# Group averages of a preactivated convolution: bf16 matmuls on three parts made by GpSimd in place of fp32 matmuls

## The chip, the cores and the metric

The kernel runs on one core of a Trainium2 chip. The metric is the device time of one execution in microseconds. The kernel before takes 1545.76 us, the median of three runs (1544.26 to 1546.04).

## The reference

The input is x of 32 images, 192 channels, 56 x 56, fp32. The output is x plus a 3 x 3 convolution (192 to 192 channels, padding 1) of the group-normalized x: 32 groups of 6 channels, mean and variance over a group's 6 x 56 x 56 values.

```python
def _gn(v, G=32, eps=1e-5):
    g = v.reshape(B_, G, C_ // G, H_, W_)
    m = jnp.mean(g, axis=(2, 3, 4), keepdims=True)
    s = jnp.var(g, axis=(2, 3, 4), keepdims=True)
    return ((g - m) / jnp.sqrt(s + eps)).reshape(v.shape)

x = x + conv3x3(_gn(x), weight) + bias
```

## The kernel before

**Tiles.** Images are taken in 16 pairs. A pair is three tiles on 128 partitions: A and B hold the first 128 channels of its first and second image, R the remaining 64 channels of both, 64 partitions each. Two pairs are in SBUF at a time (`par`). The rows of an image go in four steps j = 0 to 3 of 16, 12, 16 and 12 output rows. The convolution is done by a transform over four output rows (six points). VectorE makes differences and the six points (`differences`, `quads`, `transform`), ScalarE scales them by 1/deviation to fp16 (`high`, line 463), VectorE makes the fp16 remainder (`low`, line 618), the R part is copied into stacked tiles `st` by DMAs, and TensorE makes the products (line 341) in three stages of two points each, in the order A, B, R within a stage. A unit (one stage of one tile) is 28 matmuls or, for R, 28 pairs that run side by side. ScalarE copies each unit out of PSUM (`copy_stage`, line 475); VectorE puts the rows together (`halve`, `rows`, lines 626 and 641 to 644) and adds x and bias (`add_x`, line 652). SyncE stores the rows, and once the last rows of a pair are stored, it loads the pair that follows into the same place (lines 226 and 231).

**What overlaps.** During step j TensorE multiplies step j, VectorE prepares step j + 1 and finishes step j - 1. A unit's copy needs TensorE's products, and TensorE's next stage of the same tile needs that copy.

**Statistics.** While a pair is multiplied, ScalarE makes the statistics of the next pair p between its copies, in an order written out by hand: `sum_x` for A behind step 0, for B and R in step 1 (line 394; each waits for the load of its tile, and what follows in ScalarE's queue waits with it), then `split_means` (lines 401 and 404), the sums of squares (line 410) for A at the end of step 1, for B in step 2 ahead of the copy of unit (0, B), `centre` behind that copy, the sum of squares for R and `split_spreads` (line 442) behind the copy of (0, R) and `high` of A, ahead of the copy of (1, A).

**Averages.** A group's six channels lie on six partitions, so the average over a group is a matmul with a 128 x 128 matrix that holds 1/6 where two channels share a group. There are four such matrices, as a group can lie across tiles A and R. `average(0)` (line 313) averages the means and `average(1)` the spreads (sum of squares about a channel's own mean, plus what the group's mean adds). Each is four fp32 matmuls with two columns; in the trace they are eight passes. They stand in TensorE's queue in step 2: the first ahead of unit (0, B), the second ahead of unit (1, R). `centre` (lines 416 to 430) takes the mean out of PSUM. `deviation` (lines 452 and 456) takes the variance and its square root, between the copies of (1, B) and (1, R). `inverse` (lines 563 to 570, four dependent instructions of three elements on VectorE) refines 1/deviation; its steps lie in step 2 among `halve`, `differences` and `quads`. `high` for the next pair's first step, at the end of step 3, needs it.

**ScalarE's queue in step 2** around the change: copy (1, A), copy (1, B), `deviation`, copy (1, R), `high` of B, copy (2, A) and on. VectorE's queue in step 2: `low` of B (needs `high` of B), `halve` of B, inverse 1 and 2, `halve` of R, inverse 3, `differences` and `quads` for R of the next pair, inverse 4; then step 3 begins with `transform` of R.

GpSimd does nothing in this kernel but four memsets of constants at the start.

Of the kernel before, what the change touches and what calls it, by code (L numbers as in the profile page):

```python
# [44 lines left out]
BF16 = mybir.dt.bfloat16  # L45
I32 = mybir.dt.int32
ALU = mybir.AluOpType
ACT = mybir.ActivationFunctionType
AX = mybir.AxisListType

P = 128
IMAGES, CH, H, W = 32, 192, 56, 56
REST = CH - P
# [28 lines left out]
def group_matrices():  # L82

    a = np.arange(P) // PER_GROUP
    r = (P + np.arange(P) % REST) // PER_GROUP
    mats = [a[:, None] == a, r[:, None] == a, a[:, None] == r, r[:, None] == r]
    return (np.stack(mats, axis=1) / PER_GROUP).astype(np.float32)
# [5 lines left out]
def preact_conv(nc, x, w_cols, bias, matrices, identity, out):  # L93

    with ExitStack() as ctx:
        def sb(name, shape, dt=F32):
            return ctx.enter_context(nc.sbuf_tensor(name, shape, dt))

        def sem(name):
            return ctx.enter_context(nc.semaphore(name))  # L100
# [21 lines left out]
        mats = sb("mats", [P, 4, P])  # L122
# [56 lines left out]
        moments_out = sem("moments_out")  # L179
        centred = sem("centred")  # L180
        mean_ready = sem("mean_ready")
        spread_ready = sem("spread_ready")
        var_ready = sem("var_ready")
# [22 lines left out]
        SUMS, CENTRED = 10, 7  # L206
# [15 lines left out]
        def _(sp):  # L222
# [42 lines left out]
            sp.dma_start(mats[:], matrices).then_inc(const_loaded, 16)  # L265
# [41 lines left out]
        def _(pe):  # L307
            def average(rnd):

                src = (split_mean, split_spread)[rnd]  # L310
                for at, mats_ in ((slice(0, 2), (AA, RA)), (slice(2, 4), (AR, RR))):
                    for i, mat in enumerate(mats_):
                        mm = nc.tensor.matmul(ps[:, STAT + rnd, at], mats[:, mat], src[:, 2 * i:2 * i + 2],  # L313
                                              start=(i == 0), stop=(i == 1))
                mm.then_inc(moments_out, 1)
# [41 lines left out]
            pe.wait_ge(const_loaded, 64)  # L357
            pe.wait_ge(summed, 9)
            average(0)
            pe.wait_ge(spread_ready, 1)  # L360
            average(1)

            def body(n, last=False):
                for j in range(STEPS):
                    k = STEPS * n + j
                    for stage in range(STAGES):
                        for t in (A, B, R):
                            if stage == 0 and t != R:
                                pe.wait_ge(low_ready[t], k + 1)
                                pe.wait_ge(stacked[j % 2][t], STACK_INC * (2 * n + j // 2 + 1))  # L370
                            if (j, stage, t) == (2, 0, B) and not last:
                                pe.wait_ge(summed, SUMS * (n + 1) + 7)
                                average(0)
                            if (j, stage, t) == (2, 1, R) and not last:
                                pe.wait_ge(spread_ready, n + 2)
                                average(1)
                            if k == 0 and t == A:
                                pe.wait_ge(weights_ready, stage + 1)
                            pe.wait_ge(copied[t], STAGES * k + stage + 1)
                            stage_of_products(stage, t, j)  # L380
# [7 lines left out]
        def _(act):  # L388
# [23 lines left out]

            def centre(p, par):

                act.wait_ge(moments_out, 2 * p + 1)
                nc.scalar.mul(mean[:, 0:2], ps[:, STAT, 0:2], -1.0).then_inc(centred, 1)
                for i in (0, 1):
                    mine = slice(i * REST, (i + 1) * REST)
                    nc.scalar.mul(mean[mine, 2:3], ps[mine, STAT, 2 + i:3 + i], -1.0).then_inc(centred, 1)
                act.wait_ge(centred, CENTRED * p + 3)  # L420
# [7 lines left out]
                act.wait_ge(centred, CENTRED * p + 4)  # L428
# [17 lines left out]
            def deviation(p):  # L446

                act.wait_ge(moments_out, 2 * p + 2)
                for at, mine, col in ((slice(0, 2), slice(0, P), slice(0, 2)),
                                      (slice(2, 3), slice(0, REST), slice(2, 3)),  # L450
                                      (slice(2, 3), slice(REST, P), slice(3, 4))):
                    ins = nc.scalar.activation(ve[mine, at], ps[mine, STAT + 1, col], ACT.Identity,
                                               bias=eps[mine], scale=1.0 / (H * W))
                ins.then_inc(var_ready, 1)
                act.wait_ge(var_ready, p + 1)
                nc.scalar.activation(sd[:], ve[:], ACT.Sqrt).then_inc(sd_ready, 1)
# [37 lines left out]
            def body(m, first=False, last=False):  # L494
                for par in (0, 1):
                    final = last and par == 1
                    p, p_par = 2 * m + par + 1, 1 - par
                    for j in range(STEPS):
# [28 lines left out]
                        copy_stage(1, k, B, j)  # L527
                        if stats == 2:
                            deviation(p)
                        copy_stage(1, k, R, j)  # L530
# [12 lines left out]


        @block.vector
        def _(dve):
# [212 lines left out]
            def body(m, first=False, last=False):  # L759
                for par in (0, 1):  # L760
                    final = last and par == 1
                    p = 2 * m + par + 1
                    for j in range(STEPS):
# [32 lines left out]
                        if stats:  # L796
                            inverse(p, 1)
                            inverse(p, 2)
                        halve(k, R, j)
                        if stats:  # L800
                            inverse(p, 3)
# [5 lines left out]
                        if stats:  # L807
                            inverse(p, 4)
# [26 lines left out]
```

## Time and profile before

| what | value |
|---|---|
| median of three runs | 1545.76 us |
| profiled execution, its time | 1543.59 us |
| its span | 1541.8 us |
| TensorE busy | 1480.2 us, 96%, 21776 matmuls |
| VectorE busy | 1369.0 us, 89% |
| ScalarE busy | 900.8 us, 58% |
| GpSimd busy | 0.2 us |
| granted TensorE clock in the profiled execution | 0.997 of full speed |
| DMA | 239.28 MB, 155 GB/s |

Busy time of TensorE counts pipelined matmuls by their modelled ends, so it says how seldom the engine has nothing in flight, not how near it is to its peak. The chain of work that ended last is followed back from the last instruction to what released it, and shows on which engine time was spent that nothing hid. In a timeline, an entry can hold several instructions (xN), and its time runs from the start of the first to the end of the last. Idle time in brackets is that of the engine just before the instruction, with what ended it.

### The profile page before, as it was taken

How to read it: one execution, taken by the hardware profiler on the slowest of the kernel's cores; microseconds unless marked ns; L12 is line 12 of the kernel's file. 1: busy time of each engine (PE TensorE's matmuls, PEld its weight loads, DVE VectorE, ACT ScalarE, POOL GpSimd, SP SyncE). 2: the span in 40 equal slices, each digit the busy share in tenths (PEclk: the TensorE clock that was granted, in tenths of full speed). 3: DMA queues.
4: the chain of work that ended last, by engine and by line, in shares of the span. 5: the costliest groups of instructions: out<-in, count | busy, mean ns of one | idle time of the engine just before them, and what ended most of it. 6: DMA issues, size and time to landing. Idle time of an engine off the chain costs nothing.

```text
span 1541.8 us, 49923 instructions
## 1 busy us (share of the span) xinstructions
PE 1480.2 (96%) x21776; PEld 1396.7 (91%) x21776; DVE 1369.0 (89%) x2804; ACT 900.8 (58%) x1362; POOL 0.2 (0%) x4
## 2 busy tenths in 40 slices
PE   1599999999999999999999999999999999999998
PEld 1499999999999999999999999999999999999997
DVE  7998989989898998989998898998989898898995
ACT  6275573936657385564846657384564846557442
POOL 0000000000000000000000000000000000000000
PEclk9999999999999999999999999999999999999999
DMA  6364736638375474736738375474826638374442
GB/s 179 74 198 124 211 100 183 191 84 254 92 212 136 121 215 123 218 93 201 183 85 245 94 209 137 129 217 113 239 73 201 181 85 244 96 217 128 130 102 92
DMA packets 77914, 239.28 MB, mean 155 GB/s; under 512 B 13696, under 2 KB 13824, under 8 KB 71552
## 3 DMA queue, kind: packets, MB, share of 16 engines
q1 hardware_dynamic: 77696, 236.10, 55.0%
q8 instruction: 170, 2.79, 0.8%
q14 instruction: 48, 0.39, 0.1%
HBM read 79.17 MB, written 77.07 MB: 101 GB/s over the span
## 4 chain that ended last, share of the span: by engine, by line
PE 61%; DVE 19%; DMA 8%; ACT 7%; issue 4%; SPq 0%; ACTq 0%; DVEq 0%
PE ps L341 59%; DMA xt<-x 7%; DVE va L618 3%; DVE xt L652 2%; ACT unread L410 2%; DVE diff L579 2%; DVE v L605 2%; ACT va L463 2%; PE ps L313 1%; DVE vr L618 1%; ACT unread L394 1%; DVE v L608 1%; DMA out<-xt 1%; DVE rest L626 1%; DVE v L610 1%
## 5 line engine op out<-in xcount | busy, mean ns | idle before, releaser
L341 PE MATMUL ps<-va,ua 128*128 128x224 f16 (+3 forms) x13824 | 1096.1, 249 | 22.9 <-DVE va L618 16.7
L341 PEld LDWEIGHTS ps<-va,ua 128*128 128x128 f16 (+1 forms) x13824 | 882.4, 102 | 95.1 <-issue 36.2
L475 ACT ACTIVATE prod<-ps,unscale 128x448 f32<-128x448 f32 (+1 forms) x576 | 329.9, 584 | 492.6 <-PE ps L341 491.1
L341 PE MATMUL ps<-st,ur 128*128 128x224 f16 (+3 forms) x4608 | 488.1, 248 | 0.4 <-issue 0.4
L341 PEld LDWEIGHTS ps<-st,ur 128*128 128x128 f16 (+1 forms) x4608 | 313.0, 102 | 3.7 <-issue 0.6
L618 DVE SCALAR_TENSOR_TENSOR va<-v,rstd,va 128x1008 f16<-128x1008 f32 (+1 forms) x128 | 185.0, 1446 | 136.1 <-ACT va L463 136.0
L341 PE MATMUL ps<-st,us 128*128 128x224 f16 (+3 forms) x1536 | 286.4, 247 | 0.0
L341 PE MATMUL ps<-st,ul 128*128 128x224 f16 (+3 forms) x1536 | 285.9, 247 | 0.0
L652 DVE SCALAR_TENSOR_TENSOR xt<-part,biases,xt 128x896 f32<-128x896 f32 (+1 forms) x192 | 198.2, 1033 | 0.1
L463 ACT ACTIVATE va<-v,rstd 128x1008 f16<-128x1008 f32 (+1 forms) x128 | 162.9, 1273 | 43.0 <-DVE v L610 42.8
L579 DVE TENSOR_TENSOR diff<-xt 128x896 f32<-128x896 f32 (+1 forms) x192 | 186.4, 971 | 0.2
L394 ACT ACTIVATE unread<-xt 128x3136 bf16<-128x3136 f32 x48 | 135.2, 2816 | 39.2 <-DMA xt<-x 38.9
L410 ACT ACTIVATE unread<-xt,neg_mean 128x3136 bf16<-128x3136 f32 x48 | 139.3, 2902 | 0.1
L605 DVE SCALAR_TENSOR_TENSOR v<-diff 128x168 f32<-128x168 f32 (+1 forms) x384 | 121.2, 359 | 0.0
L341 PEld LDWEIGHTS ps<-st,ul 128*128 128x128 f16 (+1 forms) x1536 | 116.2, 102 | 2.4
L626 DVE SCALAR_TENSOR_TENSOR rest<-prod 128x448 f32<-128x448 f32 (+1 forms) x192 | 103.9, 562 | 16.1 <-ACT prod L475 16.1
L341 PEld LDWEIGHTS ps<-st,us 128*128 128x128 f16 (+1 forms) x1536 | 116.4, 102 | 0.9
L463 ACT ACTIVATE vr<-v,rstd 128x1344 f16<-128x1344 f32 x64 | 81.5, 1273 | 53.2 <-DVE v L610 49.3
L602 DVE SCALAR_TENSOR_TENSOR v<-diff 128x448 f32<-128x448 f32 (+1 forms) x192 | 108.1, 563 | 0.0
L590 DVE SCALAR_TENSOR_TENSOR quad<-xt 128x448 f32<-128x448 f32 (+1 forms) x192 | 108.0, 563 | 0.0
L618 DVE SCALAR_TENSOR_TENSOR vr<-v,rstd,vr 128x1344 f16<-128x1344 f32 x64 | 92.4, 1444 | 1.9 <-ACT vr L463 1.8
L608 DVE SCALAR_TENSOR_TENSOR v<-quad,mean 128x224 f32<-128x224 f32 (+1 forms) x192 | 80.5, 419 | 0.0
(69 smaller groups left out, 572.5 us busy)
## 6 DMA issues: line engine op xcount, KB each, us to landing
xt<-x SPq DMA_DIRECT2D x32, 1568.0 KB, 10.7
st<-vr SPq DMA_DIRECT2D x192, 174.0 KB, 4.0
out<-xt SPq DMA_DIRECT2D x64, 448.0 KB, 5.6
xt<-x SPq DMA_DIRECT2D x32, 784.0 KB, 16.2
st<-vr SPq DMA_DIRECT2D x192, 130.5 KB, 2.4
out<-xt SPq DMA_DIRECT2D x64, 336.0 KB, 3.2
out<-xt SPq DMA_DIRECT2D x64, 224.0 KB, 3.2
st<-vr SPq DMA_DIRECT2D x64, 173.9 KB, 4.5
```

Of the source, the lines that this page charges most:

```text
L341: mm = nc.tensor.matmul(ps[at, CHAINS * t + chain, 0:n * W], lhs, tile_of(i, which, kx), start=(stage == 0 and i_term == 0), stop=(i_term ...
L394: nc.scalar.activation(unread[:], x_flat(par, t), ACT.Copy, accum_out=total[:, t:t + 1])\
L410: nc.scalar.activation(unread[:], x_flat(par, t), ACT.Square, bias=neg_mean[:, t:t + 1], accum_out=squares[:, t:t + 1]).then_inc(summed, 1)
L463: nc.scalar.mul(to[:, :, :, 1:1 + W].rearrange("p t s c -> p (t s) c"), v[:, 0:n].rearrange("p t s c -> p (t s) c"), rstd[:, par, t:t + 1])\
L475: nc.scalar.mul(prod[:, t, stage, :, 0:n], ps[:, CHAINS * t:CHAINS * (t + 1), 0:n], unscale[:, c:c + 1])\
L579: nc.vector.tensor_tensor(diff[:, 0:n].rearrange("p t i c -> p (t i c)"), g[:, 2:OUT * n + 2].rearrange("p h c -> p (h c)"), g[:, 0:OUT * ...
L590: nc.vector.scalar_tensor_tensor(quad[:, 0:n].rearrange("p t i c -> p t (i c)"), d12, -4.0, d34, ALU.mult, ALU.add).then_inc(quaded, 1)
L602: nc.vector.scalar_tensor_tensor(v[:, 0:n, 4:6].rearrange("p t i c -> p t (i c)"), d01, -4.0, d23, ALU.mult, ALU.add)
L605: nc.vector.scalar_tensor_tensor(v[:, 0:n, SLOT[i]], diff[:, 0:n, 1], 2.0, diff[:, 0:n, 2], ALU.mult, sign)
L618: nc.vector.scalar_tensor_tensor(view(1), v[:, 0:n].rearrange("p t s c -> p (t s) c"), rstd[:, par, t:t + 1], view(0), ALU.mult, ALU.subtr ...
L626: nc.vector.scalar_tensor_tensor(rest[:, t, :, 0:n], prod[:, t, 0, :, 0:n], 2.0, prod[:, t, 1, :, 0:n], ALU.mult, ALU.subtract).then_inc(h ...
L652: nc.vector.scalar_tensor_tensor(y, part[:, t % 2, 0:n].rearrange("p t i c -> p (t i c)"), biases[:, t // 2:t // 2 + 1], y, ALU.add, ALU.add)\
```

## The change

The matrices hold 0 and 1 in place of 0 and 1/6, and are copied once to bf16 by GpSimd. The four columns to be averaged are split by GpSimd into three bf16 parts whose sum is the fp32 value (copy to bf16, subtract, copy the remainder to bf16, subtract), in four instructions that wait for each other through a semaphore. The average is four bf16 matmuls with six columns (three parts of two columns), and waits for the parts (`pieces_ready`). ScalarE adds the three parts while it reads PSUM: four activations with an accumulated output, which also apply the factor 1/6 (`whole`), in `centre` and in `deviation`.

Three things stand at another place. The second average goes from ahead of unit (1, R) to ahead of unit (2, A) in step 2. `deviation` goes behind the copy of (1, R), ahead of `high` of B. The four steps of `inverse` go together, behind `quads`.

```diff
-        return (np.stack(mats, axis=1) / PER_GROUP).astype(np.float32)
+        return np.stack(mats, axis=1).astype(np.float32)
...
-            def average(rnd):
+            def average(p, rnd):
-                src = (split_mean, split_spread)[rnd]
-                for at, mats_ in ((slice(0, 2), (AA, RA)), (slice(2, 4), (AR, RR))):
+                pe.wait_ge(pieces_ready, 2 * p + rnd + 1)
+                for at, mats_ in ((0, (AA, RA)), (8, (AR, RR))):
                     for i, mat in enumerate(mats_):
-                        mm = nc.tensor.matmul(ps[:, STAT + rnd, at], mats[:, mat], src[:, 2 * i:2 * i + 2],
+                        mm = nc.tensor.matmul(ps[:, STAT + rnd, at:at + 6], mats[:, mat],
+                                              pieces[:, rnd, i].rearrange("p s c -> p (s c)"),
                                               start=(i == 0), stop=(i == 1))
...
                             if (j, stage, t) == (2, 0, B) and not last:
-                                pe.wait_ge(summed, SUMS * (n + 1) + 7)
-                                average(0)
-                            if (j, stage, t) == (2, 1, R) and not last:
-                                pe.wait_ge(spread_ready, n + 2)
-                                average(1)
+                                average(n + 1, 0)
+                            if (j, stage, t) == (2, 2, A) and not last:
+                                average(n + 1, 1)
...
+            def whole(rnd, scale, to, done):
+                for i, (t, mine, at) in enumerate(((A, slice(0, P), 0), (B, slice(0, P), 1),
+                                    (R, slice(0, REST), 8), (R, slice(REST, P), 9))):
+                    nc.scalar.activation(unsummed[mine, rnd, i], ps[mine, STAT + rnd, at:at + 5:2], ACT.Copy, scale=scale,
+                                         accum_out=to[mine, t:t + 1]).then_inc(done, 1)
...
                 act.wait_ge(moments_out, 2 * p + 1)
-                nc.scalar.mul(mean[:, 0:2], ps[:, STAT, 0:2], -1.0).then_inc(centred, 1)
-                for i in (0, 1):
-                    mine = slice(i * REST, (i + 1) * REST)
-                    nc.scalar.mul(mean[mine, 2:3], ps[mine, STAT, 2 + i:3 + i], -1.0).then_inc(centred, 1)
-                act.wait_ge(centred, CENTRED * p + 3)
+                whole(0, -1.0 / PER_GROUP, mean, centred)
+                act.wait_ge(centred, CENTRED * p + 4)
...
                 act.wait_ge(moments_out, 2 * p + 2)
-                for at, mine, col in ((slice(0, 2), slice(0, P), slice(0, 2)),
-                                      (slice(2, 3), slice(0, REST), slice(2, 3)),
-                                      (slice(2, 3), slice(REST, P), slice(3, 4))):
-                    ins = nc.scalar.activation(ve[mine, at], ps[mine, STAT + 1, col], ACT.Identity,
-                                               bias=eps[mine], scale=1.0 / (H * W))
-                ins.then_inc(var_ready, 1)
-                act.wait_ge(var_ready, p + 1)
-                nc.scalar.activation(sd[:], ve[:], ACT.Sqrt).then_inc(sd_ready, 1)
+                whole(1, 1.0 / (PER_GROUP * H * W), var, picked)
+                act.wait_ge(picked, 4 * (p + 1))
+                nc.scalar.activation(ve[:], var[:], ACT.Identity, bias=eps[:])
+                nc.scalar.activation(sd[:], var[:], ACT.Sqrt, bias=eps[:]).then_inc(sd_ready, 1)
...
                         copy_stage(1, k, B, j)
+                        copy_stage(1, k, R, j)
                         if stats == 2:
                             deviation(p)
-                        copy_stage(1, k, R, j)
                         if ahead:
                             high(k + 1, B, par_n, jn)
...
+        @block.gpsimd
+        def _(pool):
+            def split(p, rnd, src):
+                at = LINKS * (2 * p + rnd)
+                part = lambda s_: pieces[:, rnd, :, s_]
+                rest_ = remain[:].rearrange("p (i c) -> p i c", i=2)
+                if p:
+                    pool.wait_ge(moments_out, 2 * p + rnd - 1)
+                nc.gpsimd.tensor_copy(part(0), src[:].rearrange("p (i c) -> p i c", i=2)).then_inc(pieced, 1)
+                pool.wait_ge(pieced, at + 1)
+                nc.gpsimd.tensor_tensor(rest_, src[:].rearrange("p (i c) -> p i c", i=2), part(0), ALU.subtract)\
+                  .then_inc(pieced, 1)
+                pool.wait_ge(pieced, at + 2)
+                nc.gpsimd.tensor_copy(part(1), rest_).then_inc(pieced, 1)
+                pool.wait_ge(pieced, at + 3)
+                nc.gpsimd.tensor_tensor(part(2), rest_, part(1), ALU.subtract).then_inc(pieced, 1)
+                pool.wait_ge(pieced, at + 4)
+                pool.sem_inc(pieces_ready, 1)
+
+            pool.wait_ge(const_loaded, 64)
+            nc.gpsimd.tensor_copy(mats[:], wide_mats[:]).then_inc(mats_ready, 1)
+            for p in range(PAIRS):
+                pool.wait_ge(summed, SUMS * p + (7 if p else 9))
+                split(p, 0, split_mean)
+                pool.wait_ge(spread_ready, p + 1)
+                split(p, 1, split_spread)
...
                         halve(k, B, j)
-                        if stats:
-                            inverse(p, 1)
-                            inverse(p, 2)
                         halve(k, R, j)
-                        if stats:
-                            inverse(p, 3)
                         if further:
...
                             quads(k + 2, R, *second)
                         if stats:
-                            inverse(p, 4)
+                            for step in (1, 2, 3, 4):
+                                inverse(p, step)
```

## Rows read from the trace of the kernel before

**Rows 1.** Chain that ended last: shares; then first and last of fifteen second averages (start, time).

```profile
PE 61%; DVE 19%; DMA 8%; ACT 7%; issue 4%; SPq 0%; ACTq 0%; DVEq 0%
...
122.63 1.05 PE ps L313 x8
...
1413.89 1.05 PE ps L313 x8
```

**Rows 2.** Timeline of ScalarE: start us, us, instruction, idle before and releaser.

```profile
218.46 0.63 ACT L475 ACTIVATE prod<-ps,unscale 128x448 f32<-128x448 f32 x1 [1.98 <-PE ps L341]
...
283.34 2.82 ACT L394 ACTIVATE unread<-xt 128x3136 bf16<-128x3136 f32 x1 [0.55 <-DMA xt<-x]
...
311.13 0.64 ACT L475 ACTIVATE prod<-ps,unscale 128x448 f32<-128x448 f32 x1 [1.98 <-PE ps L341]
311.66 1.13 ACT L463 ACTIVATE va<-v,rstd 128x1008 f16<-128x1008 f32 x1
...
402.88 0.64 ACT L475 ACTIVATE prod<-ps,unscale 128x448 f32<-128x448 f32 x1 [1.98 <-PE ps L341]
...
1233.55 0.63 ACT L475 ACTIVATE prod<-ps,unscale 128x448 f32<-128x448 f32 x1 [1.98 <-PE ps L341]
...
1298.33 2.82 ACT L394 ACTIVATE unread<-xt 128x3136 bf16<-128x3136 f32 x1 [0.96 <-DMA xt<-x]
```

**Rows 3.** Timeline of VectorE: in the preamble, then in step 2 of a pair.

```profile
42.01 0.17 DVE L563 RECIPROCAL r<-sd 128x3 f32<-128x3 f32 x1
...
42.69 1.35 DVE L716 SCALAR_TENSOR_TENSOR ua<-xt,ua 128x1152 f16<-128x1152 f32 x1
...
307.79 0.63 DVE L626 SCALAR_TENSOR_TENSOR rest<-prod 128x448 f32<-128x448 f32 x1 [0.41 <-ACT prod L475]
312.83 1.27 DVE L618 SCALAR_TENSOR_TENSOR va<-v,rstd,va 128x1008 f16<-128x1008 f32 x1 [4.41 <-ACT va L463]
...
314.55 0.17 DVE L563 RECIPROCAL r<-sd 128x3 f32<-128x3 f32 x1
...
314.83 0.62 DVE L626 SCALAR_TENSOR_TENSOR rest<-prod 128x448 f32<-128x448 f32 x1
```

**Rows 4.** Chain that ended last, in order of time, between two averages.

```profile
220.16 1.27 DVE va L618
...
265.26 18.06 DMA xt<-x
```

**Rows 5.** Timeline of TensorE around both averages of one pair.

```profile
294.66 0.96 PE L313 MATMUL ps<-split_mean,mats 128*128 128x2 f32 x8
295.48 1.05 PE L341 MATMUL ps<-va,ua 128*128 128x224 f16 x9
...
298.15 0.26 PE L341 MATMUL ps<-st,us 128*128 128x224 f16 x1
298.34 1.08 PE L341 MATMUL ps<-va,ua 128*64 128x224 f16 x18
...
306.67 0.26 PE L341 MATMUL ps<-st,us 128*128 128x224 f16 x1
...
308.14 1.08 PE L341 MATMUL ps<-va,ua 128*64 128x224 f16 x18
```

**Rows 6.** Timeline of ScalarE: small instructions of the statistics.

```profile
292.30 0.20 ACT L410 ACTIVATION_READ_ACCUMULATOR unread<-xt,neg_mean 128x1 f32 x1
292.39 0.97 ACT L475 ACTIVATE prod<-ps,unscale 128x336 f32<-128x336 f32 x2
...
299.40 0.17 ACT L416 ACTIVATE mean<-ps 128x2 f32<-128x2 f32 x1
299.46 0.35 ACT L419 ACTIVATE mean<-ps 64x1 f32<-64x1 f32 x2
...
306.13 0.97 ACT L442 ACTIVATE split_spread<-squares,dev 128x1 f32<-128x1 f32 x4
```

**Rows 7.** Timeline of GpSimd: one of the four instructions that it has.

```profile
0.27 0.10 POOL L829 MEMSET const-float32-1.0<- 128x1 f32 x1
```

More of the change, by code:

```diff
@@ L120, in preact_conv @@
         us = sb("us", [P, POINTS, CH], F16)
-        mats = sb("mats", [P, 4, P])
+        wide_mats = sb("wide_mats", [P, 4, P])
+        mats = sb("mats", [P, 4, P], BF16)
+        pieces = sb("pieces", [P, 2, 2, 3, 2], BF16)
+        remain = sb("remain", [P, 4])
+        unsummed = sb("unsummed", [P, 2, 4, 3])
+        var = sb("var", [P, 3])
         ident = sb("ident", [P, P])
@@ L179, in preact_conv @@
         moments_out = sem("moments_out")
+        mats_ready = sem("mats_ready")
+        pieced = sem("pieced")
+        pieces_ready = sem("pieces_ready")
+        picked = sem("picked")
         centred = sem("centred")
@@ L182, in preact_conv @@
         spread_ready = sem("spread_ready")
-        var_ready = sem("var_ready")
         sd_ready = sem("sd_ready")
@@ L205, in preact_conv @@
         STEP_PRODUCTS = 3 * STAGES
-        SUMS, CENTRED = 10, 7
+        SUMS, CENTRED = 10, 8
         CREDIT = 16
@@ L264, in _ @@
                 load(0, 0, t)
-            sp.dma_start(mats[:], matrices).then_inc(const_loaded, 16)
+            sp.dma_start(wide_mats[:], matrices).then_inc(const_loaded, 16)
             sp.dma_start(biases[:, 0:1], bias[0:P]).then_inc(const_loaded, 16)
@@ L356, in _ @@
               .then_inc(spread_out, 1)
-            pe.wait_ge(const_loaded, 64)
-            pe.wait_ge(summed, 9)
-            average(0)
-            pe.wait_ge(spread_ready, 1)
-            average(1)
+            pe.wait_ge(mats_ready, 1)
+            average(0, 0)
+            average(0, 1)
             def body(n, last=False):
@@ L371, in body @@
                             if (j, stage, t) == (2, 0, B) and not last:
-                                pe.wait_ge(summed, SUMS * (n + 1) + 7)
-                                average(0)
-                            if (j, stage, t) == (2, 1, R) and not last:
-                                pe.wait_ge(spread_ready, n + 2)
-                                average(1)
+                                average(n + 1, 0)
+                            if (j, stage, t) == (2, 2, A) and not last:
+                                average(n + 1, 1)
                             if k == 0 and t == A:
@@ L427, in centre @@
                 ins.then_inc(mean_ready, 1)
-                act.wait_ge(centred, CENTRED * p + 4)
+                act.wait_ge(centred, CENTRED * p + 5)
                 for t in (A, B, R):
@@ L542, in _ @@
                 body(m, first=m == 0, last=m == PAIRS // 2 - 1)
+        @block.gpsimd
+        def _(pool):
+            LINKS = 4
+            def split(p, rnd, src):
[21 more added lines that the diff above has]
+                split(p, 1, split_spread)
         @block.vector
```

## The prediction

> **What bounds the kernel now.** I read the share of busy time first, then the chain of work that ended last, then the timelines of TensorE, ScalarE and VectorE around the two averages, because the change touches only these. TensorE is busy 96% of the span, yet the chain runs on it for 61% only; VectorE, the DMAs and ScalarE hold 34% [rows 1]. So two paths of nearly equal length run beside each other. The distance between two second averages, over the fourteen steady intervals of the run, is (1413.89 - 122.63)/14 = 92.23 us [rows 1]. I measure each pair of images from its T: the ScalarE copy of products (step 2, stage 1, tile R), which TensorE releases. From T to T it takes 92.67 us in one pair (218.46 to 311.13) and 91.75 in the next (to 402.88) [rows 2]. 91.75 is TensorE alone. The rest is made as follows.
>
> At T + 0.53 ScalarE starts `high` of tile B [rows 2], and VectorE has stood idle for 4.41 us for it [rows 3]. From `low` at 220.16 (1.70 after T = 218.46) the chain stays on VectorE up to the last `add_x` of the pair before, without a gap, goes through the store, and then through the load of the next images, which lands after 18.06 us [rows 4]. The sum over tile R (`sum_x`) waits for this load. It stands in ScalarE's queue ahead of copies for which TensorE waits. I call its start S: S - T is 64.88 us in the pair at 218.46 and 64.78 in the last one, 1298.33 - 1233.55 [rows 2]; the mean of the fourteen is 64.3 (63.7 to 65.2). Where S is late, the next T follows it by a fixed 27.8 us (311.13 - 283.34) [rows 2]. Where S comes by about T + 64.0, TensorE does not notice. So this loop is as long as TensorE's own work, and a cut on TensorE alone is partly eaten.
>
> **TensorE's part.** The first average, eight fp32 passes, takes 295.48 - 294.66 = 0.82 us [rows 5]. The second one: from the last product before it to the next one 308.14 - 306.67 = 1.47 us, where the same boundary without an average takes 298.34 - 298.15 = 0.19 [rows 5]; it costs 1.28, of which some 0.21 is the wait for the spread. It becomes four bf16 matmuls with six columns. No row shows such a small bf16 matmul. Bounds: 0.03 us each (a third of the 0.10 at which the 128x224 products follow each other) and 0.10 each (an fp32 pass now) [rows 5]. I take 0.07, so 0.28 for an average. The first average saves 0.54. The second goes behind T, which takes 1.28 out of the stretch from S to T and puts 0.28 into the stretch after T.
>
> **ScalarE's part.** `whole` makes four activations with an accumulator out of three plain ones. An accumulator read lets the next instruction start after 0.09 us (292.30 to 292.39), a small activation out of PSUM after 0.06 (299.40 to 299.46) [rows 6]. With 0.08 for the activation, four pairs take 0.68 us; at least 0.60, and if nothing overlaps (0.17 + 0.20 us) 1.5. In `centre` this comes before T with ScalarE only 0.4 us later than now; the copy of tile R behind it is due much later (308.14 less the savings) [rows 5], so it costs nothing by itself, but the spread is ready 0.4 later.
>
> The larger edit is that `deviation` now stands behind the copy at T and ahead of `high` of tile B. Before, it ran in a gap: ScalarE was idle for 1.98 us before that copy [rows 2]. Now: `whole` 0.68, end of its last result and the semaphore 0.13, `ve` and `sd` with a bias pointer 0.2 each (four such take 0.97) [rows 6], in sum 1.21 us by which `high` and all behind it are late. Bounds 1.1 and 2.0. Behind `low` there is no cover up to the load.
>
> **VectorE's part.** The four steps of `inverse` were spread among long instructions: about 0.28 us for the first two (314.55 to 314.83) and 0.07 for each other, 0.42. Now they follow each other, and each needs the one before: in the preamble, where they already do so, 42.01 to 42.69 = 0.68 us [rows 3]. That adds 0.26 us, in the same stretch. Both together delay the load by D = 1.21 + 0.26 = 1.47 us.
>
> **GpSimd's part.** Four small dependent instructions for each average. The trace has only its memsets, 0.10 us each [rows 7], which depend on nothing. A dependent step on VectorE takes 0.17 to 0.2 (0.68 for four) [rows 3]. Below, 0.1 a step (0.4 for the chain, P); above, I allow 0.75 a step, some three times the 0.24 that ScalarE's small instructions take (0.97 for four) [rows 6]. I take 0.35 each and 0.1 for the semaphore: P = 1.5. For the first average there is cover: 8.5 us from the end of the last `sum_x` to the average (283.34 + 2.82 to 294.66) [rows 2, 5], less three small instructions. For the second: the spread is ready at S + 23.8 (306.13 + 0.97 - 283.34) [rows 2, 6], with 0.4 more S + 24.2; TensorE comes to the new place just before the next T, at S + 25.8 (next T at S + 26.0, below, less the latency of the last product). So P up to about 1.6 is covered. A longer P holds TensorE and, as ScalarE's `deviation` waits for the average, adds to D nearly one for one. The preamble I cost at nothing: `inverse` starts at 42.01 there because VectorE has other work ahead of it [rows 3]. If that cover were gone, the longer chain (P and 1.3 us) would cost under 3 us, once; the same holds for the copy of the matrices.
>
> On the shared port: while GpSimd splits the spread, VectorE has one instruction of 0.63 us (307.79) and is then idle to 312.83 [rows 3]. The Trainium skill (SBUF — State Buffer, "Who interferes with whom") says that a VectorE instruction with two SBUF inputs and a GpSimd instruction that reads SBUF exclude each other for a whole instruction. By that rule P would grow by up to 0.6 us, to 2.1, and the time by about 4 us; the trace of before has no such pair.
>
> **The sum.** New mean S - T = 64.3 + 1.47 = 65.8. From S to the next T: 27.8 - 1.28 - 0.82 + 0.28 = 26.0. New interval 91.8 us against 92.23. Two of the fourteen intervals are longer than their S explains, by some 1.5 us together; nothing in the change takes this away, so I keep 0.1 an interval. Fourteen intervals: 14 x (92.23 - 91.9) = 4.7 us. The stretch ahead of the first T has both averages and no late load: 0.54 + 1.07 = 1.6 saved; the average behind the last T costs 0.3. In sum 6.0 us. The profiled execution took 1543.59 us (span 1541.8): it becomes 1537.6. It lies 2.2 below the median of the runs, 1545.76, so the median becomes 1539.8, 0.4% faster.
>
> **Rivals.**
> 1. GpSimd's chain is late. At P = 3.1 (0.75 a step), 1.5 us are not covered, D grows by 1.3 (0.2 of slack on ScalarE), and 14 x 1.3 = 18 turns the gain into +12: 1558. It decides from P = 2.3 (0.55 a step, no gain left); slower by 0.2% from 2.5. For it: four dependent steps and no row for one. Against it: VectorE is idle then. 20%.
> 2. The delay is larger than I price it, without GpSimd: accumulator reads that don't overlap (D + 0.6), or the load, moved deeper into the 0.65 us-apart `st` transfers of the next step, that stretches by a third. D + 0.6 gives 14 x 0.6 = 8.4 more: 1548, no change. 15%.
> 3. The load takes up D (it ends by what else the DMA engines carry), and TensorE alone sets the pace: 91.75 - 1.07 - 0.54 + 0.28 = 90.4 an interval, 26 us less, 1519. For it: S - T scatters by 1.5 us with VectorE's part constant, so the DMAs have play. Against it: ScalarE's sum waits for the load in every pair that I looked at. 8%; a part of it, say 1530, another 5%.
> 4. The change doesn't do what it says: a small bf16 matmul costs as much as two fp32 passes (0.2 each). Then 14 x 0.5 = 7 of the gain are gone: 1547, no change. 5%.
>
> **How the numbers follow.** My forecast has 47% (own range 1534 to 1544), the rivals 20, 15, 8 + 5 and 5%. A measurement of this kernel can tell about 0.2%, 3.1 us. Faster: nine tenths of the forecast's 47, rival 3, a little of rival 2: 56%, of which I keep 54. Slower: most of rival 1, the end of rival 2: 21%. The same: 25%. The range takes in rivals 1 and 2 and the smaller half of 3: 1529 to 1559.
>
> **What would show it.** Right: the second average's eight passes become four matmuls and under 0.4 us; `high` of tile B starts 1.6 to 1.9 us after T instead of 0.53; `low` follows; S comes 1.3 to 1.8 later after T; TensorE waits for `prod` in nearly every pair at step 1, some 1.4 us instead of 0.5; no wait for `pieces` over 0.3. Wrong: TensorE or ScalarE waiting for GpSimd by a microsecond in each pair (rival 1); S - T unchanged and intervals near 90.4 (rival 3); VectorE instructions stretched beside GpSimd's. The forecast falls if D is not what lies ahead of the load.

## The result, and the profile after

| | before | after |
|---|---|---|
| median of six runs | 1545.9 us | 1537.5 us |
| lowest to highest | 1544.3 to 1546.1 | 1534.1 to 1540.7 |
| profiled execution, its span | 1543.59, 1541.8 us | 1536.33, 1534.6 us |
| TensorE busy | 1480.2 us | 1454.8 us |
| ScalarE busy | 900.8 us | 916.0 us |
| GpSimd busy | 0.2 us | 57.6 us |
| mean distance from T to T, fourteen intervals | 92.23 us | 91.84 us |
| its lowest and highest | 91.74 and 93.01 us | 90.62 and 94.91 us |

The ratio is 0.9948, with an interval from 0.9932 to 0.9964: 0.5% faster. TensorE lost 25 us of busy time, the kernel gained 8.

As ahead of the prediction, T is ScalarE's copy of unit (1, R) in step 2, and S the start of `sum_x` for tile R. First, of the page of after, the chain that ended last, in shares by engine.

```profile
DVE 35%; PE 32%; DMA 19%; ACT 8%; issue 5%; SPq 1%; POOL 0%; DVEq 0%; ACTq 0%; POOLq 0%
```

TensorE's waits between 200 and 1490 us, in the kernel before and in the kernel after: who waited for whom, us in total, times, longest.

```profile
PE ps L341 <- ACT prod L475: 2.5, 7, 0.6
PE ps L313 <- ACT split_spread L442: 1.4, 6, 0.2
...
PE ps L350 <- ACT prod L480: 17.2, 19, 3.2
```

TensorE's share of the chain went from 61% [rows 1] to 32%; VectorE, the DMAs and ScalarE hold 62%. TensorE waits 17.2 us for copies that stand behind a load, where it waited 2.5 us in the same stretch of the kernel before.

These waits are of two kinds. In step 1 ScalarE sums tile B ahead of the copy of (0, B), and tile R ahead of the copy of (1, B), and each sum waits for its own load. In one pair, two sums of ScalarE and the two waits of TensorE behind them:

```profile
275.11 2.82 ACT L399 ACTIVATE unread<-xt 128x3136 bf16<-128x3136 f32 x1 [1.16 <-DMA xt<-x]
...
278.74 0.84 PE L350 MATMUL ps<-va,ua 128*128 128x168 f16 x9 [1.00 <-ACT prod L480]
...
282.09 2.82 ACT L399 ACTIVATE unread<-xt 128x3136 bf16<-128x3136 f32 x1 [1.24 <-DMA xt<-x]
...
286.26 0.84 PE L350 MATMUL ps<-va,ua 128*128 128x168 f16 x9 [0.89 <-ACT prod L480]
```

Eight of the nineteen waits, 9.9 of the 17.2 us, stand behind the sum of tile B; the other 7.3 us stand behind that of tile R.

TensorE around both averages of the same pair as in [rows 5].

```profile
293.31 0.26 PE L350 MATMUL ps<-st,us 128*128 128x224 f16 x1
293.41 0.24 PE L321 MATMUL ps<-pieces,mats 128*128 128x6 bf16 x4
293.52 1.05 PE L350 MATMUL ps<-va,ua 128*128 128x224 f16 x9
...
307.57 0.27 PE L350 MATMUL ps<-st,us 128*64 128x224 f16 x2
307.88 0.26 PE L321 MATMUL ps<-pieces,mats 128*128 128x6 bf16 x4
307.99 1.05 PE L350 MATMUL ps<-va,ua 128*128 128x224 f16 x9
```

The first average costs 0.11 us in place of 0.82. The second comes 0.31 us after the last product, 0.1 of which is the wait for the parts.

ScalarE in the same pair: S, then the copy at T (307.88), then what now lies between it and `high` of B (309.77).

```profile
282.09 2.82 ACT L399 ACTIVATE unread<-xt 128x3136 bf16<-128x3136 f32 x1 [1.24 <-DMA xt<-x]
...
307.88 0.63 ACT L480 ACTIVATE prod<-ps,unscale 128x448 f32<-128x448 f32 x1 [0.30 <-PE ps L350]
308.41 0.17 ACT L422 ACTIVATE unsummed<-ps 128x3 f32<-128x3 f32 x1
308.46 0.20 ACT L422 ACTIVATION_READ_ACCUMULATOR unsummed<-ps 128x1 f32 x1
308.55 0.17 ACT L422 ACTIVATE unsummed<-ps 128x3 f32<-128x3 f32 x1
...
308.97 0.17 ACT L422 ACTIVATE unsummed<-ps 64x3 f32<-64x3 f32 x1
309.15 0.20 ACT L422 ACTIVATION_READ_ACCUMULATOR unsummed<-ps 64x1 f32 x1
309.38 0.30 ACT L460 ACTIVATE ve<-var,eps 128x3 f32<-128x3 f32 x1
309.59 0.28 ACT L461 ACTIVATE sd<-var,eps 128x3 f32<-128x3 f32 x1
309.77 1.12 ACT L468 ACTIVATE va<-v,rstd 128x1008 f16<-128x1008 f32 x1
```

`high` starts 1.89 us after T, and [rows 2] has 0.53: 1.36 later. From the start of the first accumulating pair to that of the second it takes 0.14 us. From the start of the last one to `ve` at 309.38 it takes 0.41, and that has the end of its read in it, 309.35, for which `ve` waits.

VectorE behind it, and the four steps of `inverse` in a row.

```profile
310.93 1.27 DVE L653 SCALAR_TENSOR_TENSOR va<-v,rstd,va 128x1008 f16<-128x1008 f32 x1 [3.22 <-ACT va L468]
...
314.73 0.17 DVE L598 RECIPROCAL r<-sd 128x3 f32<-128x3 f32 x1
...
315.40 0.62 DVE L637 SCALAR_TENSOR_TENSOR v<-diff 128x448 f32<-128x448 f32 x1
```

`low` starts at T + 3.05 (before 1.70), `inverse` takes 0.67 us. The last `add_x` of the pair before, first in the kernel before (T = 311.13), then after (T = 307.88):

```profile
353.14 0.93 DVE L652 SCALAR_TENSOR_TENSOR xt<-part,biases,xt 128x672 f32<-128x672 f32 x1
...
351.51 0.90 DVE L687 SCALAR_TENSOR_TENSOR xt<-part,biases,xt 128x672 f32<-128x672 f32 x1
```

It ends at T + 44.54 (within 0.01) in all fourteen intervals of after, and ended at 42.93 in all fourteen of before: D = 1.61. S moved from 64.30 to 65.98 on the mean (+1.68), and the next T follows S by 25.8 us (307.88 - 282.09), where it was 27.8.

GpSimd splitting the spread of this pair: the first two and the last instruction.

```profile
306.46 0.19 POOL L561 CAST pieces<-split_spread 128x4 bf16<-128x4 f32 x1 [19.47 <-ACT split_spread L451]
306.73 0.20 POOL L563 TENSOR_TENSOR remain<-split_spread,pieces 128x4 f32<-128x4 f32 x1
...
307.26 0.51 POOL L568 TENSOR_TENSOR pieces<-remain,pieces 128x4 bf16<-128x4 f32 x1
```

A dependent step takes 0.27 us; the last one is 0.31 longer than its like. The whole chain takes 1.4 us from the start of the first to the average, and 1.5 from the end of the spread (306.39).

### The profile page after: what moved, and what is told of

Same layout as the page of the kernel before. It is cut to its first block, busy times and chain, and to the rows that moved or that the text cites. A ratio compares the mean times of both kernels' runs of the same rounds, so it can differ in the third digit from the quotient of the medians.

```text
span 1534.6 us, 50036 instructions
## 1 busy us (share of the span) xinstructions
PE 1454.8 (95%) x21648; PEld 1370.4 (89%) x21648; DVE 1373.9 (90%) x2804; ACT 916.0 (60%) x1538; POOL 57.6 (4%) x133
## 4 chain that ended last, share of the span: by engine, by line
DVE 35%; PE 32%; DMA 19%; ACT 8%; issue 5%; SPq 1%; POOL 0%; DVEq 0%; ACTq 0%; POOLq 0%
PE ps L350 31%; DMA xt<-x 16%; DVE xt L687 5%; DVE diff L614 5%; DVE va L653 4%; DVE v L640 3%; ACT unread L399 3%; DVE vr L653 3%; DMA out<-xt 3%; DVE rest L661 2%; DVE v L643 2%; DVE v L637 2%; DVE v L645 2%; DVE part L676 2%; DVE part L677 2%
## 5 line engine op out<-in xcount | busy, mean ns | idle before, releaser
L480 ACT ACTIVATE prod<-ps,unscale 128x448 f32<-128x448 f32 (+1 forms) x576 | 326.1, 582 | 369.1 <-PE ps L350 366.6
```

What stands on the lines that cost most here:

```text
L480: nc.scalar.mul(prod[:, t, stage, :, 0:n], ps[:, CHAINS * t:CHAINS * (t + 1), 0:n], unscale[:, c:c + 1])\
```

## The experiments

Two readings stood against each other. The theory of the loop: a delay ahead of `high` of B runs through VectorE, the store and the load to `sum_x`, and TensorE waits for it. The rival: TensorE's own work and its waits for the split parts make the time. A second rival was that GpSimd and VectorE hinder each other. In the table, the ratio is to the kernel before, run beside each, and T to T is the mean of fourteen intervals in the profiled execution. Some of these means hold one long interval in which a load came late: 94.9 us in the kernel after, 93.9 in e1, 92.6 in e2, 94.2 in e3. In e10, S is not comparable with the others, as the sum of R stands behind one more copy there.

| kernel | low after T | mean S - T | T to T | median us | ratio to before |
|---|---|---|---|---|---|
| before | 1.69 | 64.30 | 92.23 | 1545.9 | |
| after | 3.05 | 65.98 | 91.84 | 1537.5 | 0.9948 (0.9932 to 0.9964) |
| e1 | 3.06 | 65.88 | 91.75 | 1531.7 | 0.9907 (0.9889 to 0.9926) |
| e2 | 1.69 | 64.47 | 90.57 | 1520.7 | 0.9836 (0.9818 to 0.9854) |
| e3 | 1.69 | 64.34 | 90.61 | 1518.8 | 0.9821 (0.9806 to 0.9837) |
| e4 | 2.49 | 65.18 | 92.99 | 1556.7 | 1.0065 (1.0048 to 1.0082) |
| e5 | 1.69 | 64.36 | 94.30 | 1575.0 | 1.0191 (1.0176 to 1.0207) |
| e6 | 3.84 | 66.61 | 92.39 | 1549.6 | 1.0027 (1.0018 to 1.0036) |
| e7 | 1.69 | 64.42 | 90.91 | 1526.2 | 0.9872 (0.9851 to 0.9892) |
| e8 | 1.69 | 64.42 | 91.73 | 1536.2 | 0.9942 (0.9927 to 0.9956) |
| e9 | 3.06 | 62.64 | 90.05 | 1511.7 | 0.9780 (0.9764 to 0.9796) |
| e10 | 1.69 | 65.11 | 90.36 | 1514.9 | 0.9796 (0.9777 to 0.9814) |

**e1: inverse apart again.** Against the changed kernel:

```diff
                         halve(k, B, j)
+                        if stats:
+                            inverse(p, 1)
+                            inverse(p, 2)
                         halve(k, R, j)
+                        if stats:
+                            inverse(p, 3)
...
                         if stats:
-                            for step in (1, 2, 3, 4):
-                                inverse(p, step)
+                            inverse(p, 4)
```

> The changed kernel, with the four steps of inverse back at the places they had before the change (among halve, differences and quads). Theory of the loop (what delays VectorE's stretch behind T delays the load of the next pair, and TensorE waits for it): VectorE's last add_x of the pair before ends 0.2 to 0.3 us earlier after T (44.3 instead of 44.54), S comes at 65.7 instead of 65.98, the interval is 91.6 instead of 91.84, and the time falls by 3 to 4 us to about 1534. Rival (TensorE's own work and its waits for the split parts make the time, VectorE's delay does not count): no change, 1537.5 within 2.

The last `add_x` ends at T + 44.29 instead of 44.54, as expected; S came down by 0.10 us, and 0.3 were expected. The time is 0.4% less than the changed kernel's by the ratios, the mean interval of the profiled execution only 0.09 us less. The sign and the 0.25 us of delay are shown; how much time that is worth is not, as the landing of a load scatters by more.

**e2: deviation behind `high`.** Against the changed kernel:

```diff
                         copy_stage(1, k, R, j)
-                        if stats == 2:
-                            deviation(p)
                         if ahead:
                             high(k + 1, B, par_n, jn)
+                        if stats == 2:
+                            deviation(p)
```

> The changed kernel, with deviation one place further back in ScalarE's queue: behind high of tile B instead of ahead of it. Theory of the loop: low of B starts 1.7 us after T instead of 3.05, S falls from 65.98 to about 64.6 after T, the interval from 91.84 to about 90.4 (TensorE's own work is 90.1), and the time by 14 x 1.4 = 20 us to about 1518. Rival (TensorE's own work and its waits for the split parts make the time): no change, 1537.5. Second rival (GpSimd and VectorE block each other and this eats the rest of the gain): no change either, as GpSimd's instructions stay where they are.

1520.7 us; `low`, S and the interval came out within 0.2 us of what was expected, the time 3 us above it. One place in ScalarE's queue is worth 17 us. No instruction was taken out, and GpSimd's work is the same, so both rivals fall.

**e3: both.** The diffs of e1 and e2 together.

> Both: deviation behind high of tile B, and the four steps of inverse apart as before the change. Theory of the loop: the delay D is gone, S about 64.3 after T as before the change, the interval 90.2 to 90.4, TensorE nearly always busy, 1515 to 1518. Rival (TensorE and its waits for the parts): 1537.5. If sd is not ready when the first step of inverse stands at the head of VectorE's queue, VectorE waits some tenths and this is no better than e2.

ScalarE's timeline in one pair of e3:

```profile
218.54 0.64 ACT L480 ACTIVATE prod<-ps,unscale 128x448 f32<-128x448 f32 x1 [0.89 <-PE ps L350]
219.07 1.13 ACT L468 ACTIVATE va<-v,rstd 128x1008 f16<-128x1008 f32 x1
```

TensorE's waits from 200 to 1490 us in e3:

```profile
PE ps L350 <- ACT prod L480: 1.8, 4, 0.8
```

`high` is at T + 0.53 again; TensorE's wait for the load fell from 17.2 to 1.8 us. It is 2 us faster than e2. In the profiled executions the intervals are not shorter (90.61 and 90.57 us), and 1.3 us of the gain lies ahead of the first T. VectorE stands idle ahead of the first step of `inverse` in no pair, so that step does not have to wait for `sd`.

**e4: the late deviation alone, in the kernel before.**

```diff
-                        if stats == 2:
-                            deviation(p)
                         copy_stage(1, k, R, j)
+                        if stats == 2:
+                            deviation(p)
```

> The kernel before, fp32 averages and no GpSimd, with one edit: deviation behind the copy of (1, R), ahead of high of B, as in the changed kernel. Theory of the loop: deviation takes about 0.95 us there, low of B starts 2.65 us after T instead of 1.69, S comes 0.95 later, and the interval grows from 92.23 to about 93.1: 1545.9 + 12 = 1558. Rival (only TensorE's work counts): 1546, no change, as nothing on TensorE is touched.

10 us slower, with nothing changed on TensorE. The delay is 0.80 us, and 0.95 were expected: three plain activations and the root take less than I had priced (`high` at T + 1.33). S moved by 0.88, T to T by 0.76.

**e5: split and bf16 matmuls alone, all three places as before.** Against the changed kernel; besides the diff below, `inverse` stands apart as in e1.

```diff
-                            if (j, stage, t) == (2, 2, A) and not last:
+                            if (j, stage, t) == (2, 1, R) and not last:
...
-                        copy_stage(1, k, R, j)
                         if stats == 2:
                             deviation(p)
+                        copy_stage(1, k, R, j)
```

> The bf16 averages and GpSimd's split alone: second average, deviation and inverse at the places that they have before the change. Theory of the loop: the second average now waits for GpSimd's chain, 1.45 us behind the spread (ready 24.3 us after S), and TensorE has one unit less of work ahead of it: it stands still some 2.8 us in each pair. T follows S by about 29.0 instead of 25.8, D is 0 (low of B at T + 1.7), S - T 64.3: interval 93.3, time about 1557. Rival (GpSimd's chain is hidden at the old place as well): D is 0 and TensorE has its 1.9 us back, interval 90.4, about 1518.

The direction was right, the size was not: 1575.0, with T to T at 94.30 instead of 93.3. TensorE waits 37.8 us for GpSimd in fourteen pairs, 2.7 each, as expected. In one pair the wait was 2.3 us, in another 2.9 us; TensorE's timeline of both:

```profile
315.23 0.25 PE L321 MATMUL ps<-pieces,mats 128*128 128x6 bf16 x4 [2.32 <-POOLq L570]
315.41 1.08 PE L350 MATMUL ps<-va,ua 128*64 128x224 f16 x18
316.32 0.46 PE L350 MATMUL ps<-st,ur 128*64 128x224 f16 x6
...
501.65 0.25 PE L321 MATMUL ps<-pieces,mats 128*128 128x6 bf16 x4 [2.93 <-POOLq L570]
501.83 1.38 PE L350 MATMUL ps<-va,ua 128*64 128x224 f16 x18
503.01 0.78 PE L350 MATMUL ps<-st,ur 128*64 128x224 f16 x6
```

And three stretches, one ahead of the second wait and two behind it: from and to, busy time and instructions of each engine (TensorE, its weight loads, VectorE, ScalarE, GpSimd), granted clock, share of the DMAs, GB/s.

```profile
497.00:500.00 3.00, 1.73 (x18) 1.43 (x15) 3.00 (x8) 2.96 (x6) 0.00 (x0) 1.00 0.93 292
501.60:505.00 3.40, 3.35 (x44) 3.29 (x46) 0.00 (x0) 1.41 (x10) 0.00 (x0) 0.62 0.38 90
505.00:508.00 3.00, 3.00 (x37) 2.75 (x34) 0.00 (x0) 1.57 (x2) 0.00 (x0) 0.86 0.03 5
```

Behind the second of these waits the granted clock fell to its lower level (1.2 GHz) for a part of the last two stretches. The same products that took 0.46 us took 0.78, and T came 30.3 to 31.5 us after S in such intervals instead of 29.0. There are eight of them among the fourteen: 1.6 x 8 = 13 us of the 18 that I missed. A ninth fall lies ahead of the first T, which comes at 128.3 us where it came at 126.6 before. The rest, some 3 us, isn't accounted for. The length of the wait alone doesn't decide it: of the fifteen second averages the clock fell behind seven of the nine with the longer waits (2.8 to 2.9 us), and behind two of the six with the shorter ones (2.3 to 2.4).

**e6: GpSimd's chain longer by 1.07 us.** Against the changed kernel (the tile `spare` and the semaphore are left out here):

```diff
                 pool.wait_ge(spread_ready, p + 1)
+                for i in range(4):
+                    if i:
+                        pool.wait_ge(spared, 4 * p + i)
+                    nc.gpsimd.tensor_copy(spare[:, i % 2], spare[:, 1 - i % 2] if i else split_spread[:]).then_inc(spared, 1)
+                pool.wait_ge(spared, 4 * p + 4)
                 split(p, 1, split_spread)
```

> The changed kernel, with four more dependent small GpSimd instructions (0.27 us each, 1.07 in sum) ahead of the split of each spread. The chain of the kernel has no slack at its new place (TensorE waits 0.1 us for it), so the second average comes 1.07 later, TensorE waits that long behind T, and deviation, which waits for the average ahead of high of B, is 0.8 to 0.9 late. Theory of the loop: low at T + 3.9, S at 66.8, interval 92.7, time about 1550. Rival (TensorE pays its own wait only, and its later wait for the load shrinks by as much): 1537.5, no change.

1549.6 us. ScalarE's timeline in one pair of e6 shows that `deviation` now waits for the average, ahead of `high`:

```profile
310.39 0.63 ACT L482 ACTIVATE prod<-ps,unscale 128x448 f32<-128x448 f32 x1 [0.29 <-PE ps L352]
311.73 0.17 ACT L424 ACTIVATE unsummed<-ps 128x3 f32<-128x3 f32 x1 [0.71 <-PE ps L323]
...
313.11 1.12 ACT L470 ACTIVATE va<-v,rstd 128x1008 f16<-128x1008 f32 x1
```

TensorE's waits from 200 to 1490 us in e6:

```profile
PE ps L323 <- POOLq L572: 15.3, 14, 1.1
PE ps L352 <- ACT prod L482: 12.0, 18, 1.3
```

A microsecond of GpSimd costs 12 us of the kernel. Of the 10.2 us between the two profiled spans, 7.7 lie in the fourteen intervals, the rest ahead of the first T and behind the last. `low` came 0.79 us later and T to T rose by 0.55, or by 0.78 if the one interval of 94.9 us in the kernel after is left out. This is what rival 1 of the prediction would have been.

**e7: the same 1.07 us in e3's kernel.** The diff of e6, made to e3.

> As e6 (1.07 us more of dependent GpSimd work ahead of the split of each spread), but in e3's kernel, where deviation stands behind high of tile B. Theory of the loop: the late average no longer holds up high, low stays at T + 1.69 and S at 64.3; TensorE waits 1.1 us behind T and so is that much later at the load, which it then rarely waits for. Interval 91.1 to 91.2, against 90.6 of e3: 1518.8 + 8 = 1527. Rival (a wait for the parts costs its full length wherever deviation stands): 1.07 x 14 = 15 more, 1534.

1526.2 us, 7.4 more than e3: `low` stays at T + 1.69, T to T is 90.6 in seven of the fourteen intervals. TensorE waits 9.3 us for the parts in fourteen pairs, 0.5 in most and 1.1 at most, where 1.1 was expected in each: S stands 26.5 us ahead of the next T here on the mean, and 25.8 in e6, so a part of the longer chain is covered. Behind `high`, the same late average costs TensorE's wait and no more.

**e8: the places alone, fp32 averages, no GpSimd.** Against the kernel before:

```diff
-                            if (j, stage, t) == (2, 1, R) and not last:
+                            if (j, stage, t) == (2, 2, A) and not last:
...
-                        if stats == 2:
-                            deviation(p)
                         copy_stage(1, k, R, j)
                         if ahead:
                             high(k + 1, B, par_n, jn)
+                        if stats == 2:
+                            deviation(p)
```

> The kernel before with places changed alone, fp32 averages and no GpSimd: the second average ahead of (2, A) instead of (1, R), deviation behind high of tile B. Theory of the loop: D is 0, T follows S by 27.8 - 1.28 = 26.5, so S (64.3) no longer binds, and TensorE alone sets the pace with 91.7 an interval (its two fp32 averages included): 14 x 0.5 = 7 us less than before, about 1538.5, where the changed kernel is as well. Rival (the gain of the change comes from the cheap matmuls alone): no change against before, 1546.

1536.2 us: two moved statements do for the kernel before what the whole change did. T to T is 91.57 in ten of the fourteen intervals, TensorE's own work with fp32 averages. The bf16 averages are then worth 1536.2 - 1518.8 = 17 us, once the load is not in the way.

**e9: half of each load.** The rows from 28 on of all but the first two pairs are not loaded, so the output is that of old data there. The loads of R are cut in the same way.

```diff
+                n = H if first in (0, 2) else H // 2
                 if t != R:
-                    sp.dma_start(xt[:, par, t, 1:H + 1],
-                                 x[bass.ds(first + t, 1), 0:P].rearrange("n c h w -> (n c) h w"))\
+                    sp.dma_start(xt[:, par, t, 1:n + 1],
+                                 x[bass.ds(first + t, 1), 0:P, 0:n].rearrange("n c h w -> (n c) h w"))\
...
```

> The changed kernel with the loads of all pairs but the first two cut to the first 28 rows of each image (the other rows hold old data, so the output is not the reference's). The delay D is still there, low at T + 3.05, but the load that it delays is half as long. Theory of the loop (D counts only through the load): ScalarE's sums no longer wait, TensorE has no wait at step 1, interval 90.1 to 90.3, about 1515. Rival (D counts by another way through VectorE or ScalarE, without the load): interval near 91.8, 1537.

1511.7 us, and T to T is 90.05 in all fourteen intervals. The delay is unchanged (`low` at T + 3.06), and costs nothing once the load is short. It acts through the loads alone.

**e10: places further on.** Against the changed kernel:

```diff
-                            if (j, stage, t) == (2, 2, A) and not last:
+                            if (j, stage, t) == (2, 2, B) and not last:
...
                         copy_stage(1, k, A, j)
+                        copy_stage(1, k, B, j)
                         if stats == 1:
                             sum_x(p, p_par, R, m + par, 4)
                             split_means(p)
-                        copy_stage(1, k, B, j)
                         copy_stage(1, k, R, j)
-                        if stats == 2:
-                            deviation(p)
                         if ahead:
                             high(k + 1, B, par_n, jn)
                         copy_stage(2, k, A, j)
+                        if stats == 2:
+                            deviation(p)
```

> The changed kernel with three places further on: the second average ahead of (2, B) instead of (2, A), deviation behind the copy of (2, A), and sum_x of R with split_means behind the copy of (1, B) in step 1, so that this copy never waits for the load. inverse stays together. Theory of the loop: D is 0.26 (inverse alone), the parts have 2.7 us more before TensorE needs them, and TensorE can wait for the load only where S comes later than about T + 66.4. Interval 90.05 to 90.2, TensorE alone sets the pace, 1511 to 1514, as with half the load (e9: 1511.7). Rival (a later sum makes the spread late and TensorE waits for the parts instead): interval 90.5 or more, 1518.

1514.9 us, 0.3% under e3 and 3 us above e9; the time and the interval (90.36) lie just above what was expected. TensorE waits 2.4 us for copies from 200 to 1490 us, and never for GpSimd:

```profile
PE ps L350 <- ACT prod L480: 2.4, 2, 1.3
```

T to T is 90.05 in five intervals and above 91 in two. The two waits stand in these two, at T + 63.2 and T + 63.5, ahead of the sum of R: they are for the copy of (0, B), which still stands behind the sum of tile B. The expectation had looked at the load of R alone. The load of B can still come too late; it does so seldom. This is the fastest kernel with the right work in it: 2.0% faster than before, where the change itself brings 0.5%.

## Why the prediction was right, and where its sizes were off

Forecast 1539.8, measured 1537.5; a gain of 6.0 us forecast, 8.4 measured (7.2 between the two profiled spans).

- **The loop.** D was forecast at 1.47 and measured at 1.61 us, S at T + 65.8 and measured 65.98, the interval at 91.9 (91.8 and 0.1 for gaps) and measured 91.84. e2, e4 and e9 show its three links: the place of `deviation`, the delay without any change on TensorE, and the load. That the interval fits to 0.1 us is in part luck. The delay came out 0.14 larger than priced and the stretch from S to T 0.2 shorter, and the two errors cancel; and the mean holds one interval of 94.9 us, without which the other thirteen give 91.61 us and S at T + 65.83.
- **The tile that waits.** The prediction names the sum of tile R alone. S of tile R does measure the loop, as T follows it by 25.8 us in thirteen of the fourteen intervals, but more than half of TensorE's wait (9.9 of 17.2 us) stands behind the sum of tile B, one load earlier. In sum TensorE waits 1.2 us a pair in step 1, and 1.4 were forecast; before the change it was 0.2 and not 0.5.
- **TensorE's saving.** The bf16 matmuls come 0.03 us apart, the lower bound, and not 0.07. An average costs 0.11 and not 0.28, so 0.17 more is saved for each. This term was mis-sized. It is most of what makes T follow S by 25.8 and not 26.0.
- **`whole`.** 0.68 and 0.13 for its end were forecast, 0.97 measured (308.41 to 309.38). The first two pairs take 0.14 or 0.15 each, where 0.17 was priced, the last two (on 64 partitions) 0.27 and, with the wait for its end, 0.41. `ve` and `sd` took 0.39. In sum 1.36 instead of 1.21: mis-sized, on the other side, and inside the bounds.
- **`inverse`.** 0.67 us instead of the 0.68 of the preamble; the delay of VectorE beyond `low` rose by 1.61 - 1.36 = 0.25 (0.26 forecast).
- **GpSimd.** P = 1.5 was forecast and 1.5 is measured from the end of the spread to the average, but not by my steps: 0.27 a step instead of 0.35, and 0.31 of blocking by VectorE's instruction in the last. That these two cancel is luck. The parts are just not ready: TensorE waits 0.1 us. So rival 1 did not come true, by little: e6 shows what 1.07 more would have cost, 12 us, where the forecast's one-for-one rule gives 14 x 0.9 = 13.
- **The port.** I had set the rule of the Trainium skill (SBUF — State Buffer, "Who interferes with whom"), that a GpSimd instruction which reads SBUF and a VectorE instruction with two SBUF inputs exclude each other, at up to 0.6 us of P. For GpSimd the trace agrees with it. The last step of the split starts at 307.26, and VectorE's 0.62 us instruction (307.09) ends at 307.71, the step at 307.77; in all fifteen such splits it ends 0.06 us behind that instruction. Clearer still is a first average, where the same step of 0.19 us took 1.57:

```profile
376.96 1.57 POOL L561 CAST pieces<-split_mean 128x4 bf16<-128x4 f32 x1 [69.19 <-ACT split_mean L409]
```

```profile
376.93 1.14 DVE L687 SCALAR_TENSOR_TENSOR xt<-part,biases,xt 128x896 f32<-128x896 f32 x1
377.99 0.50 DVE L661 SCALAR_TENSOR_TENSOR rest<-prod 128x336 f32<-128x336 f32 x1
```

  The first is GpSimd's timeline, the second VectorE's. GpSimd's step ends at 378.53, the second VectorE instruction at 378.49: two in a row held it off. That GpSimd holds VectorE off is not seen here: VectorE's instruction at 307.09 starts while a GpSimd step runs (306.99 to 307.18) and takes 0.62 us, as it did without GpSimd (0.63), and `add_x` ends at the same T + 42.93 in e3 as before. The first average has cover for this, so it costs nothing.
- **Outside the fourteen intervals.** Ahead of the first T, 1.95 us were saved (1.6 forecast), behind the last T 0.2 lost (0.3).

Rivals 2, 3 and 4: the delay was a little larger than priced (rival 2 in small); the load did not take it up (rival 3; S moved by 1.68 for 1.61); and a small matmul does not cost two fp32 passes (rival 4), but a third of one.

What stays open: why S, which waits for the load, scatters by 1.3 to 3.5 us between pairs with the same time of the last `add_x` (it does in every kernel here but e9), why the last accumulating pairs on 64 partitions take longer, and what decides behind which of e5's waits the clock falls. None was tried.

## What to carry to other kernels

When an engine with 96% busy time shares the chain with others, a cut on it is worth only what the second path leaves; write down that path's length and what each moved instruction adds to it, before pricing the cut. Here the cut took 25 us of TensorE's busy time and the change kept 8 of them, because a microsecond of small instructions went ahead of the one that a full engine was waiting for. In a queue written by hand, small work that nobody needs soon belongs behind the instruction that feeds the fullest stretch, and a wait for a transfer behind the copies that the busiest engine needs.

## What the runs showed of the hardware

- Four bf16 matmuls with 128 x 128 weights and six columns, in a stream of fp16 products, start 0.03 us apart, against 0.10 for a pass of an fp32 matmul with two columns.
- A dependent small step on GpSimd takes 0.27 us from start to start, with the semaphore between them, if VectorE does not hold it off. Beside VectorE instructions with two SBUF inputs, one such instruction of 0.19 us took up to 1.6 us and ended just behind them.
- TensorE's granted clock went to the lower level behind nine of e5's fifteen waits of 2.3 to 2.9 us, and the stretch from S to T then took some 1.6 us more. A wait on the busiest engine can so cost half as much again as it lasts.
